# Linear attention and gated feed-forward in one block of programs, output projection and mixture of experts in another, with PSUM shared

**Profiler page.** The page is one execution under the profiler, slowest core; times in us unless marked ns, Lnnn a source line. Parts: engine busy times, 40 slices in busy tenths (PEclk is TensorE's granted clock), DMA queues, the critical chain, the costliest instruction groups (busy, mean ns, idle before and its releaser), DMA issues. The chain is left out here.

```text
span 2637.2 us, 51130 instructions
## 1 busy us (share of the span) xinstructions
PE 2113.7 (80%) x20792; PEld 1377.3 (52%) x20792; DVE 1414.5 (54%) x2978; ACT 1016.3 (39%) x1954; POOL 862.2 (33%) x1440
## 2 busy tenths in 40 slices
PE   6888879997763477878875377788887699999997
PEld 4666645554432344555454244554466466666664
DVE  5777643324854567656734566657735434334332
ACT  2222211111325456667844456667852121221120
POOL 2444411113541765532450666423452200000000
PEclk9999989998985566776685566765687799999999
DMA  3000000003295100000054110010004000000000
GB/s 123 2 1 2 1 0 1 0 0 109 80 159 61 14 15 13 14 14 14 7 72 47 14 14 14 14 14 2 2 3 147 0 9 9 8 0 8 8 8 16
DMA packets 92569, 68.59 MB, mean 26 GB/s; under 512 B 56547, under 2 KB 83683, under 8 KB 92227
## 3 DMA queue, kind: packets, MB, share of 16 engines
q1 hardware_dynamic: 88800, 59.08, 10.9%
q10 hardware_dynamic: 3555, 6.49, 1.7%
HBM read 43.99 MB, written 20.97 MB: 25 GB/s over the span
## 5 line engine op out<-in xcount | busy, mean ns | idle before, releaser
L1311 ACT ACTIVATE att_ps_s<-att_ps_s,att_neg_max 128x256 f32<-128x256 f32 (+7 forms) x512 | 365.8, 721 | 248.5 <-DVE att_neg_max L1182 248.0
L1380 PE MATMUL att_ps_s<-k_all,att_q_blk 96*128 96x512 bf16 (+3 forms) x768 | 299.5, 490 | 110.7 <-ACT att_ps_s L1311 89.4
L1182 DVE TENSOR_REDUCE att_neg_max<-att_ps_s 128x1 f32<-128x640 f32 (+7 forms) x352 | 346.1, 1026 | 58.0 <-PE att_ps_s L1383 55.7
L1168 POOL TENSOR_TENSOR att_outer<-att_leaf,att_inverse 128x31 f32<-128x31 f32 (+15 forms) x496 | 251.9, 508 | 278.4 <-DVE att_leaf L1219 240.8
L1172 POOL TENSOR_TENSOR att_inverse<-att_inverse,att_outer 128x31 f32<-128x31 f32 (+15 forms) x496 | 268.6, 542 | 38.9
L1828 PE MATMUL moe_ps_y<-moe_w,moe_hT 128*128 128x256 f32 x1152 | 262.1, 381 | 3.1 <-DVE moe_hT L1715 3.1
L1812 PE MATMUL moe_ps_h<-moe_xT,moe_w 128*128 128x512 f32 x576 | 261.7, 598 | 0.0
L1726 DVE SCALAR_TENSOR_TENSOR moe_acc<-moe_ps_y,moe_comb,moe_acc 128x256 f32<-128x256 f32 x256 | 106.2, 477 | 288.4 <-PE moe_ps_y L1828 288.4
L1828 PEld LDWEIGHTS moe_ps_y<-moe_w,moe_hT 128*128 128x128 f32 x1152 | 219.3, 191 | 64.7 <-issue 32.5
L1336 ACT ACTIVATE att_probs<-att_ps_s 128x1024 f32<-128x1024 f32 x168 | 170.7, 1026 | 146.0 <-PE att_ps_p L1421 87.7
L1770 ACT ACTIVATE moe_hT<-moe_ps_h 128x512 f32<-128x512 f32 x128 | 69.5, 594 | 354.1 <-PE moe_ps_h L1812 288.6
(11 more groups left out here) (214 smaller groups left out, 3546.4 us busy)
## 6 DMA issues: line engine op xcount, KB each, us to landing
qk_parts<-rot_stage SPq DMA_DIRECT2D x8, 1536.0 KB, 5.9
att_q_blk<-qk_parts SPq DMA_DIRECT2D x192, 64.0 KB, 4.0
k_all<-qk_parts ACTq DMA_DIRECT2D x24, 256.0 KB, 23.3
k_all<-qk_parts SPq DMA_DIRECT2D x24, 256.0 KB, 11.3
x_rest<-x_sb SPq DMA_DIRECT2D x1, 4096.0 KB, 18.5
x_sb<-x_rest SPq DMA_DIRECT2D x8, 512.0 KB, 4.4
moe_w<-in_L_ffn_w SPq DMA_DIRECT2D x16, 256.0 KB, 5.7
out_x<-x_sb SPq DMA_DIRECT2D x8, 512.0 KB, 2.9
```

The lines of the kernel that those rows point to most:

```text
L1168: pool.tensor_tensor(t, leaf[:, k + 1:LEAF, k].unsqueeze(2).broadcast_to([P, below, w]), inverse[:, k, 0:w].unsqueeze(1).broadcast_to([P, ...
L1182: dve.tensor_reduce(neg_max[:, t.p % 2, t.a:t.a + n], room(t).rearrange("p (n w) -> p n w", n=n)[:, :, 0:W], AX, ALU.max, negate=True).the ...
L1311: last = act.activation(out, out, ACT.Exp, bias=neg_max[:, t.p % 2, h:h + 1], accum_out=total[:, t.p % 2, h:h + 1])
L1380: mm = pe.matmul(out[:, c:c + w], q_blk[0:KROWS, p % 3, h, :], k_all[0:KROWS, h, c:c + w], start=True, stop=not own)
```

**Old kernel.**

- time, median of 3 runs (lowest to highest): 2648.28 us (2639.0 to 2648.73)
- profiled execution: 2639.01 us, span 2637.2 us
- busy over the span: PE, DVE, ACT, POOL: 80%, 54%, 39%, 33%
- linear attention: from the start to about 339 us
- feed-forward: from about 340 us
- output projection: about 2002 to 2063 us
- experts: about 2064 us to the end
- stretch 322 to 345 us: PE busy, granted clock: 7.55 us of 23, 0.79
- stretch 2045 to 2069 us: PE busy, granted clock: 5.21 us of 24, 0.58
- stretch 2069 to 2085 us: PE busy, granted clock: 14.75 us of 16, 0.67

**Reference program.**

```python
def reference(...):                    # x: (4, 1024, 256), all float32
    x = L0_attn_x
    x = x + _layernorm(_L0_attn_ref(_layernorm(x), Wq, Wk, Wv, Wo, bo))           # causal linear attention, 16 heads of 16
    x = x + _layernorm(_L0_ffn_ref(_layernorm(x), w_gate, w_up, w_down))          # int32 weights / 127, hidden 768
    x = x + _layernorm(_L1_attn_ref(_layernorm(x), Wqkv, bqkv, Wd, bd))           # softmax, triangular solve, then @ Wd.T + bd
    x = x + _layernorm(_L1_ffn_ref(_layernorm(x), router_w, w1, w2, ...))         # 8 experts, top 2, and a gated shared one
    return x

def _L0_ffn_ref(x, w_gate, w_up, w_down):
    gate, up = x @ dequant(w_gate).T, x @ dequant(w_up).T
    return (silu(gate) * up) @ dequant(w_down).T
```

**Modification.**

`linear_attention_layer` and `gated_ffn_layer` become `linear_attention_and_ffn`, and `output_projection` and `moe_layer` become `projection_and_experts`. Each pair has one block. The PSUM tensor of linear attention becomes `banks`, eight banks, which the feed-forward's PSUM tiles name again; the projection writes `ps_T` and `ps_h` of the experts. The first normalisations and the casts are put into the programs of the first stage, and new waits stand before the first use of a shared bank. The loops of all four stages are as they were.

```diff
+def linear_attention_and_ffn(nc, x_sb, const, wq, wk, wv, wo, bo, x_dram, wi_gu, wi_d, ffn_loaded, load_next):
-        ps_s = ps("ps_s", [P, 4, OCT, 2, P])
-        ps_qk = ps("ps_qk", [P, 512])
-        ps_x = ps("ps_x", [P, 512])
-        ps_v = ps("ps_v", [P, 512])
-        ps_o = ps("ps_o", [P, 512])
+        banks = ps("banks", [P, 8, 512])
+        ps_s = banks[:, 0:4].rearrange("p a (o e q) -> p a o e q", o=OCT, e=2)
+        ps_qk, ps_v, ps_o, ps_x = (banks[:, n] for n in range(4, 8))
...
+        f_ps_T, f_ps_y = banks[:, 0:2], banks[:, 2:4].rearrange("p a (i c) -> p (a i) c", c=C)
+        ps_gate, ps_up = banks[:, 4:6], banks[:, 6:8]
...
             # gpsimd
                 rstd_of_x(0)
                 for s in range(-1, TILES + GT + 1):
+                    if s == TILES - 2:
+                        norm_power(ln_in, pool, 0)
...
+                run_steps(pool, GROUPS, ffn_step)
             # vector
+                def ffn_step(g, b, first, last):
+                    for c in range(MC):
+                        if c == 1 and first:
+                            dve.wait_ge(m["x_added"], TILES)
+                        if c == 1 and not last:
+                            inputs(g + 1)
+                        if c == 3 and not last:
+                            ffn_norm(g + 1)
...
+                def cast(n):
+                    dve.wait_ge(ffn_loaded, 48)
+                    src, out = ((wi_gu[:, 0], w_gu[:, 0]), (wi_gu[:, 1], w_gu[:, 1]), (wi_d[:], w_d))[n]
+                    dve.tensor_copy(out, src).then_inc(fm["w_cast"], 1)
...
                     if is_tile(s + 2):
                         features(s + 2)
+                    if s == TILES - 3:
+                        dve.wait_ge(m["x_added"], GT)
+                        inputs(0)
+                    if s == TILES - 1:
+                        ffn_norm(0)
+                    if TILES - 8 <= s < TILES - 5:
+                        cast(s - TILES + 8)
+                run_steps(dve, GROUPS, ffn_step)
             # scalar, after its last tile
+                f_turned(0, 0)
+                run_steps(act, GROUPS, ffn_step)
             # tensor, after its last step
+                pe.wait_ge(m["masked"], 2 * TILES)
                 turn(0)
-                pe.wait_ge(m["w_cast"], 3)
-                run_steps(pe, GROUPS, step)
+                pe.wait_ge(fm["w_cast"], 3)
+                pe.wait_ge(m["qk_taken"], TILES)
+                pe.wait_ge(m["state_masked"], TILES)
+                pe.wait_ge(m["y_biased"], TILES)
+                run_steps(pe, GROUPS, ffn_step)
...
+def projection_and_experts(nc, x_sb, x_rest, const, w_out, b_out, a_sb, load_next, weights, w_loaded, out):
...
         ps_T = ps("ps_T", [P, KC, GW])
         ps_h = ps("ps_h", [P, 2, KC, GW])
+        ps_prj = ps_h[:].rearrange("p b k (i c) -> p b (k i) c", c=C)
         ps_y = ps("ps_y", [P, GT, C])
             # gpsimd
+                def project_step(g, b, pair, first, last):
...
+                    pool.tensor_tensor(xs, xs, prj_z[:], ALU.add).then_inc(pm["x_added"], 1)
+                    if g == GROUPS - 4:
+                        norm_power(ln_in, pool, 0)
             # vector
-                inputs(0)
-                norm(0)
+                def project_step(g, b, pair, first, last):
...
+                    norm_apply(ln_prj, dve, lambda i: prj_z[:, i, :], lambda i: prj_y[:, i, :], g, pm["y_normed"])
+                    if g == GROUPS - 4:
+                        inputs(0)
+                    if g == GROUPS - 3:
+                        norm(0)
+
+                dve.wait_ge(pm["w_loaded"], 32)
+                run_pairs(dve, GROUPS, project_step)
                 route(0, 0)
+                dve.wait_ge(pm["x_added"], GROUPS)
                 run_steps(dve, GROUPS, step)
             # scalar
+                gather(0, 0, 0)
+                run_pairs(act, GROUPS, project_step)
                 turned(0, 0)
                 routes(0)
                 run_steps(act, GROUPS, step)
             # tensor, in the experts' hidden(g, e, b, first)
                     if e == 0 and not first:
                         pe.wait_ge(m["gated_ready"], g * KC)
-                    elif not (first and e < 2):
+                    elif first and e < 2:
+                        pe.wait_ge(pm["y_biased"], GROUPS - 1 + e)
+                    else:
                         pe.wait_ge(m["h_ready"], g * NX + max(e - 1, 0))
...
+                turn_a(0, 0)
+                pe.wait_ge(pm["w_loaded"], 32)
+                run_pairs(pe, GROUPS, project_step)
                 turn(0)
                 pe.wait_ge(w_loaded, 16 * (2 * NE + 3))
                 route(0, 0)
                 run_steps(pe, GROUPS, step)
```

More of the change, by code:

```diff
@@ L86, in at_least, with run_steps, group_norm, norm_measure @@
         eng.wait_ge(sem, value)
-def linear_attention_layer(nc, x_sb, const, wq, wk, wv, wo, bo, x_dram, load_next):
+def run_steps(eng, n, step):
+    step(0, 0, True, False)
+    with eng.Fori(0, (n - 2) // 2) as i:
+        for j in range(2):
+            step(2 * i + 1 + j, (1 + j) % 2, False, False)
+    step(n - 1, (n - 1) % 2, False, True)
+def group_norm(sb, sem, name, eps, const):
+    return dict(eps=eps, passed=const["passed"], neg_half=const["neg_half"],
+                stats=sb(name + "_stats", [P, GT, 6]), mv=sb(name + "_mv", [P, GT, 2]),
+                var=sb(name + "_var", [P, GT]), rstd=sb(name + "_rstd", [P, GT]),
+                stats_done=sem(name + "_stats_done"), aggr_done=sem(name + "_aggr_done"),
+                var_done=sem(name + "_var_done"), rstd_done=sem(name + "_rstd_done"))
+def norm_measure(ln, dve, tile_of, g):
+    for i in range(GT):
+        last = dve.bn_stats(ln["stats"][:, i, :], tile_of(i))
+    last.then_inc(ln["stats_done"], 1)
+    hold(dve, ln["stats_done"], g + 1, ln["passed"])
+    for i in range(GT):
+        last = dve.bn_aggr(ln["mv"][:, i, :], ln["stats"][:, i, :])
+    last.then_inc(ln["aggr_done"], 1)
+    dve.wait_ge(ln["aggr_done"], g + 1)
+    dve.tensor_scalar(ln["var"][:], ln["mv"][:, :, 1], ln["eps"], None, ALU.add).then_inc(ln["var_done"], 1)
+def norm_power(ln, pool, g):
+    pool.wait_ge(ln["var_done"], g + 1)
+    pool.tensor_tensor(ln["rstd"][:], ln["var"][:], ln["neg_half"], ALU.pow).then_inc(ln["rstd_done"], 1)
+def norm_apply(ln, dve, out_of, tile_of, g, done):
+    dve.wait_ge(ln["rstd_done"], g + 1)
+    for i in range(GT):
+        last = dve.tensor_scalar(out_of(i), tile_of(i), ln["mv"][:, i, 0:1], ln["rstd"][:, i:i + 1],
+                                 ALU.subtract, ALU.mult)
+    last.then_inc(done, 1)
+def linear_attention_and_ffn(nc, x_sb, const, wq, wk, wv, wo, bo, x_dram, wi_gu, wi_d, ffn_loaded, load_next):
     with nc.cleanup_on_exit(), ExitStack() as ctx:
@@ L137, in linear_attention_layer @@
         x_loaded = [sem(f"x_loaded{n}") for n in range(BATCH + 1)]
+        w_gu, w_d = wi_gu[:].bitcast(F32), wi_d[:].bitcast(F32)
+        f_norm = sb("f_x_norm", [P, GT, C])
+        f_xT = sb("f_xT", [P, 2, KC, GW])
+        f_gated = sb("f_gated", [P, 2, GW])
+        f_hT = sb("f_hT", [P, MC, GW])
+        f_z = sb("f_z", [P, GT, C])
+        f_ps_T, f_ps_y = banks[:, 0:2], banks[:, 2:4].rearrange("p a (i c) -> p (a i) c", c=C)
+        ps_gate, ps_up = banks[:, 4:6], banks[:, 6:8]
+        ln_in = group_norm(sb, sem, "f_ln_in", EPS, const)
+        ln_out = group_norm(sb, sem, "f_ln_out", EPS / (SCALE * SCALE), const)
+        fm = {n: sem("f_" + n) for n in ("w_cast", "normed", "x_turned", "xT_ready", "gate_done",
+                                   "up_done", "gate_grown", "h_ready", "y_done", "y_normed", "x_added")}
         eye, causal, parity, block = const["eye"], const["causal_t"], const["parity"], const["block"]
@@ L206, in add_to_x @@
                     pool.tensor_tensor(x_sb[:, t, :], x_sb[:, t, :], z[:, t % GT], ALU.add).then_inc(m["x_added"], 1)
+                def ffn_step(g, b, first, last):
+                    if not last:
+                        norm_power(ln_in, pool, g + 1)
+                    norm_power(ln_out, pool, g)
+                    pool.wait_ge(fm["y_normed"], g + 1)
+                    xs = x_sb[:].rearrange("p (g i) c -> p g i c", i=GT)[:, g]
+                    pool.tensor_tensor(xs, xs, f_z[:], ALU.add).then_inc(fm["x_added"], 1)
                 rstd_of_x(0)
                 for s in range(-1, TILES + GT + 1):
+                    if s == TILES - 2:
+                        norm_power(ln_in, pool, 0)
                     if is_tile(s):
@@ L314, in norm_y, with inputs, ffn_norm, ffn_step @@
                                       ALU.subtract, ALU.mult).then_inc(m["y_normed"], 1)
+                def inputs(g):
+                    norm_measure(ln_in, dve, lambda i: x_sb[:, g * GT + i, :], g)
+                def ffn_norm(g):
+                    norm_apply(ln_in, dve, lambda i: f_norm[:, i, :], lambda i: x_sb[:, g * GT + i, :], g, fm["normed"])
```

(123 more changed lines are left out.)

224 lines of the change are left out of this document (17 added, 207 removed).

**After the run.** Faster: a run takes 0.74% less time than it did.

| | before | after |
|---|---|---|
| time, median (lowest to highest) | 2647.65 us (2639.0 to 2649.81), 6 runs | 2626.83 us (2615.09 to 2632.09), 6 runs |
| ratio after / before | | 0.9926, 95% interval 0.9904 to 0.9949 |
| profiled execution: time, span | 2639.01, 2637.2 us | 2615.09, 2613.1 us |

The change makes the kernel 0.74% faster, about 20 us, where 31 were forecast. Six runs of one kernel lie up to 17 us apart, so the stages are compared in the traces, piece by piece, and the pieces added up.

The account below looks back on a forecast made before the run. Feed-forward and experts were taken to end a fixed time after their first matmuls, so earlier starts count. 15 us at the first junction and 16.4 at the second, together 31 off 2648.3, gave 2617; predicted 2615 us, between 2602 and 2627.

Parts of the forecast that it names:

- the first junction: Linear attention to feed-forward: taking away the meeting of all engines was to give 15 us.
- an earlier start of the gate matmuls: Linear attention to feed-forward: first gate matmul near 335.3 us instead of 348.0, 12.7 us earlier.
- TensorE at full clock from the first one: Feed-forward's first gate and up matmuls: 0.43 us each and not 0.85, returning another 2.3 us.
- the casts fit into DVE's 1.7 us of idle time per tile: Linear attention's tiles: the inserted weight casts, 0.9 us each, were to fit into VectorE's idle time.
- The second junction: Projection to experts: first output matmuls were to start at 2067.8 us instead of 2084.2, 16.4 us earlier.
- the inserted statistics and normalisation: Projection, paced by VectorE: they add 3.4 us, so its products end near 2064 us and not 2060.5.
- strongest counter-case: Longer chain in linear attention and projection, 15 us, and less clock in the long stages, 17 us: 2649 us; slower, chance 0.02.

**Why the predicted gain was too large.**

Forecast were 2615 us, between 2602 and 2627, from a gain of 31 us; measured were 2626.83 us, at the upper edge of that range, and a gain of about 20 (ratio 0.9926, 0.9904 to 0.9949).

**What gave the gain.** In feed-forward and experts TensorE runs almost without gaps, so the kernel gains what their first matmuls start earlier. Two meetings of all engines were taken away, with the normalisation, transposes and routing that stood behind them. At the first junction the piece from the last projection matmuls of linear attention to the feed-forward's second transposes shrank by 15.1 us, at the second the piece from the projection's first copy to the end of the experts' first output matmuls by 10.3. That is the main cause of the measured outcome, 0.74% or about 20 us: with the first pair of layers alone in one block the trace shows 9.4 us net at that junction, with the second pair alone 10.3, and together they are the 19.7 of the whole. In time, the two kernels gained 5.0 (0.5 to 9.2) and 8.2 us (4.5 to 11.6). That is 13.2 together, 6.5 short of the traces' 19.7, and 9.4 lies just above the first interval. The shares of the two junctions are therefore known from the traces, and only roughly from the times.

**The first junction.** The prediction sized the meeting at 15 us, by an earlier start of the gate matmuls and by TensorE at full clock from the first one. It measured 15.1. The step that failed is "the casts fit into DVE's 1.7 us of idle time per tile", and with it the silence on what the inserted power does to GpSimd: nothing was subtracted for linear attention, and its last nine tiles became 5.7 us longer (86.7 and not 81.1). Idle time of VectorE was looked at, but the casts ran while GpSimd made two products of the queries (the parities), which took 2.60 us instead of 1.85, and the score matmuls wait for those; each such tile took 0.7 us more, 2.1 in all. And GpSimd, which runs its program in order, stood 2.56 us for VectorE's variance, for the first scale of the feed-forward's normalisation, ahead of the parities of the last tile but one; that tile took 13.49 us and not 10.31. With that step (the power) put behind the parities the tile took 9.33 us, of which 0.95 came from score matmuls that happened to run in 1.16 us instead of 2.10, and the stage was 3.4 us shorter. Moving the casts by half a tile did not help; that another place would is not shown.

**The second junction.** The prediction allowed 3.4 us for the inserted statistics and normalisation and had the first output matmuls start 16.4 us earlier than before. Counted from the projection's first copy they were to start at 65.8 us; they started at 69.4, and took 6.1 us instead of 3.6. The terms that were mis-sized are two. VectorE's inserted instructions were priced at their lengths before, 1.38 us for four normalisations and 0.2 for a subtraction, but were held while GpSimd added to x and took 3.40 and 2.11: 3.9 us more, where the output matmuls came 3.6 us late. And the sum had no term for the clock at this junction, though it left the routing behind the last group of the projection, and TensorE waiting for it: TensorE stood 4.07 us for the silu and then ran at a granted clock of 0.50 from 2057.4 to 2062.0 us, which made the 16 matmuls 2.5 us longer. Together 6.1 us, the difference between 16.4 and 10.3. With the normalisation and the routing moved ahead of the projection's last steps, away from GpSimd's additions, those instructions took 1.38 and 0.19 us, the output matmuls followed without a gap in 3.72 us, and the stretch shrank by another 9.9 us. About 3.9 of these are the two waits; what the earlier place in VectorE's order gave by itself was not measured apart.

The Trainium skill, page "SBUF — State Buffer", section "Who interferes with whom", says that VectorE and GpSimd share a pair of ports which one instruction holds to its end, and that a VectorE instruction in a two-port mode, or one with two inputs in SBUF against a GpSimd one that reads SBUF, waits for it. The trace agrees: the subtraction has both inputs in SBUF, took 2.11 us and ended at 2054.52, with GpSimd's addition ending at 2054.47. Four statistics instructions with one input in SBUF each, begun at 2047.45 in the middle of the same kind of addition (2046.23 to 2048.58), took their usual 1.40 us. The bias addition at 2046.19, with one input in PSUM, began 0.04 us ahead of GpSimd's, and both took their usual time, 1.23 and 2.35 us. For the normalisations, which have one tile as input, the rows show the wait (2.44 us for one of 0.41) but not the mode that they ran in.

Of TensorE's clock the Trainium skill, page "TensorE: Matmul & The Clock Gate", section "What's actually happening", says that it is halved unless activity releases it. The rows agree: the 16 output matmuls took 6.10 us behind a gap of 4.07, at a granted clock of 0.50 for the first 4.6, and 3.72 at 1.00 without a gap.

**The other side.** The prediction named as its strongest counter-case that inserted work lengthens a chain and that TensorE gets less of its clock in the long middle. The first half came true in part: 5.7 us in linear attention, and 3.6 us by which the experts' first output matmuls came later than forecast. The second is not shown: the middle, from the rotary projection's first matmul to the output projection's first copy, took between 1371.9 and 1388.5 us in the seven traces of kernels with the first pair, the second pair or both in one block, and 1372.5 in the one trace of before, which is one of that kernel's fastest runs. An estimate from the medians, with everything outside the middle taken as each kernel's own trace has it, gives the kernel before 1374, 1380 and 1381 us in three series of runs and the others 1378 to 1384: 4 to 8 us more in the series with one pair in one block or one of the moves, 2 less in the series with both moves. Since the start alone moves such an estimate by up to 4 us, a loss of a few microseconds there is neither shown nor excluded. With GpSimd's power, the casts and VectorE's first normalisation and routing moved to other places in the two stages the kernel took 2612.2 us beside 2646.5, 32.6 us less by its ratio of 0.9877 (25 to 40 us by its interval): about the 31 us that were forecast for the change, though partly by other means, since the move at the second junction also starts the routing earlier than the forecast had it.

**What to carry to other kernels.**

Merging two stages is worth the gap that TensorE shows between them, minus what the hoisted work does to the stage that takes it in. Price that work on every engine it passes through: an engine in the middle of a chain that waits in order for a hoisted value stops the chain, even though both engines have idle time. Put hoisted VectorE instructions of the kinds that waited here (a normalisation, a subtraction with both inputs in SBUF) where GpSimd stands still, and put the ones that feed the next stage's first matmuls ahead of the old stage's last outputs, so that TensorE comes to no gap that costs it its clock as well.

**What the runs showed of the hardware.**

- A VectorE instruction of 0.19 us took 2.11 us while GpSimd's 2.34 us addition ran, and four of 0.41 us took 3.40 us together; the same ones at a time when GpSimd did not add took 0.19 and 1.38 us. Four statistics instructions with one input in SBUF, begun in the middle of such an addition, took their usual 1.40 us.
- It works in the other direction too: GpSimd's two parities took 2.60 to 2.67 us beside a cast that began 0.01 us after them, and 1.82 to 1.98 without.
- The middle of the kernel, 15288 TensorE instructions without an edit, took 1371.9 to 1388.5 us in eight traces, with PE busy for 977.7 to 1003.3 us at a mean granted clock of 0.67 to 0.65. With a change of 20 us in 2640, the sum of the stretches that the edit touches told more than the time of a few runs.
- The same 16 score matmuls took 2.10 us in one tile and 1.16 in the next behind the same idle time of TensorE (2.68 and 2.64 us, in the kernel before); behind 4.07 us of idle time the granted clock was 0.50 for 4.6 us.
- The start of two profiled executions of the changed kernel differed by 3.3 us (first masking at 29.37 and 32.62 us).
